# Probabilities times V: one fp32 product, or three fp16 products of high and low parts

### Which function is being tuned?

```python
q = einsum('bnd,hde->bhne', query, Wq) + bq
k = einsum('bmd,hde->bhme', key, Wk) + bk
v = einsum('bmd,hde->bhme', value, Wv) + bv
logits = einsum('bhne,bhme->bhnm', q / sqrt(dh), k) + mask_term
attn = softmax(logits, axis=-1)
ctx = einsum('bhnm,bhme->bhne', attn, v)      # the product that is changed
out = ctx_of_all_heads @ Wo + bo
```

### What was edited?

V and the transposed probabilities are no longer kept as one fp32 number but, in the same bytes, as an fp16 high part and an fp16 low part (V without the factor 64 of its projection, the probabilities times 64). The high part of a value is written by ScalarE, the low part by VectorE, which subtracts the high part from the PSUM value. For V this holds for every 125 x 512 piece, and the ring's bank is free after VectorE. For the probabilities ScalarE now makes the high parts of both transposed halves, and VectorE the low parts of both. Each V product becomes three fp16 products (high x high, high x low, low x high), so a step issues 9 matmuls where it issued 3 fp32 ones, the heads of the group still alternating fastest.

```diff
--- before.py
+++ after.py
@@ -211,8 +211,9 @@
 
 
         ptm = sb("ptm", [P, 2 * MT * G * S])
-        pt = ptm[0:MP, :].rearrange("p (b t g n) -> p b t g n", b=2, t=MT, g=G)
         half16 = ptm[:, :].bitcast(F16)
+        pt = half16[0:MP, :].rearrange("p (x b t g n) -> p x b t g n", x=2, b=2, t=MT, g=G)
+        v16 = v[:, :, :].rearrange("p m n -> p (m n)").bitcast(F16).rearrange("p (x m n) -> p x m n", x=2, m=MT)
         o0 = KT * M
         cT = half16[:, 0:2 * o0] if first else sb("cT", [P, 2 * o0], F16)[:, :]
         cT_hi = cT[:, 0:o0].rearrange("p (t m) -> p t m", t=KT)
@@ -303,7 +304,7 @@
 
         names = ["res_loaded", "xq_loaded", "ctx_loaded0", "ctx_loaded1", "ctx_loaded2", "mask_loaded",
                  "mask_ready", "scores_ready", "ttr_done",
-                 "exp_done", "tr_a", "tr_b", "pt_a", "pt_b", "pv_ready", "pv_saved", "rsum_done", "rT_ready",
+                 "exp_done", "tr_a", "tr_b", "pt_hi_a", "pt_hi_b", "pt_a", "pt_b", "v_hi_done", "pv_ready", "pv_saved", "rsum_done", "rT_ready",
                  "rT_saved", "bc_ready", "norm_done", "ao_hi_done", "ao_lo_done", "o_ready", "res_added",
                  "x_stats", "x_mv", "xn_pool", "xn_done", "f_stats", "f_mv", "fin_pool", "fin_step", "fin_dve",
                  "x_ready",
@@ -431,12 +432,14 @@
                             pe.wait_ge(s["pt_b"], PG * (g + 1))
                             if g >= 2:
                                 pe.wait_ge(s["pv_saved"], g - 1)
-                        for i in range(3 * k, 3 * k + 3):
-                            m, b = i // G, i % G
+                        for i in range(9 * k, 9 * k + 9):
+                            (m, x), b = divmod(i // G, 3), i % G
+                            p_part, v_part = ((0, 0), (0, 1), (1, 0))[x]
                             h = g * G + b
                             last = nc.tensor.matmul(ps_pv[b * DH:(b + 1) * DH, g % 2, 0:S],
-                                                    v[0:MP, m, h * DH:(h + 1) * DH], pt[:, g % 2, m, b, :],
-                                                    start=(m == 0), stop=(m == MT - 1),
+                                                    v16[0:MP, v_part, m, h * DH:(h + 1) * DH],
+                                                    pt[:, p_part, g % 2, m, b, :],
+                                                    start=(m == 0 and x == 0), stop=(m == MT - 1 and x == 2),
                                                     tile_position=(0, b * DH), skip_group_check=True)
                         if k == PG - 1:
                             last.then_inc(s["pv_ready"], 1)
@@ -592,8 +595,8 @@
                         act.wait_ge(s["ring_full"], r + 1)
                         if kind == "value":
                             m, c = j // L.vchunks, j % L.vchunks
-                            nc.scalar.activation(v[0:MP, m, c * 512:(c + 1) * 512], o[0:MP, :], ACT.Copy)\
-                                .then_inc(s["free_act"], 1)
+                            nc.scalar.activation(v16[0:MP, 0, m, c * 512:(c + 1) * 512], o[0:MP, :], ACT.Copy,
+                                                 scale=1.0 / WSCALE).then_inc(s["v_hi_done"], 1)
                         elif kind == "ctxT":
                             nc.scalar.activation(cT_hi[:, :, j * MP:(j + 1) * MP],
                                                  o[:, 0:KT * MP].rearrange("p (t n) -> p t n", t=KT), ACT.Copy)\
@@ -615,13 +618,15 @@
                             if step >= 2:
                                 u = step - 2
                                 g = u // PG
-                                act.wait_ge(s["tr_a"], u + 1)
                                 if u % PG == 0 and g >= 2:
                                     act.wait_ge(s["pv_ready"], g - 1)
-                                nc.scalar.activation(
-                                    pt[:, g % 2, 0:3, head_of(u, G) % G, tile_of(u, G) * ST:(tile_of(u, G) + 1) * ST],
-                                    ps_tr[0:MP, 0, 0:3 * ST].rearrange("p (t n) -> p t n", t=3), ACT.Copy)\
-                                    .then_inc(s["pt_a"], 1)
+                                cols = slice(tile_of(u, G) * ST, (tile_of(u, G) + 1) * ST)
+                                for half, (ready, saved) in enumerate((("tr_a", "pt_hi_a"), ("tr_b", "pt_hi_b"))):
+                                    act.wait_ge(s[ready], u + 1)
+                                    nc.scalar.activation(
+                                        pt[:, 0, g % 2, 3 * half:3 * half + 3, head_of(u, G) % G, cols],
+                                        ps_tr[0:MP, half, 0:3 * ST].rearrange("p (t n) -> p t n", t=3), ACT.Copy,
+                                        scale=WSCALE).then_inc(s[saved], 1)
                             if step < U:
 
                                 u = step
@@ -679,6 +684,12 @@
                         kind, j = jobs[r]
                         o = ps_ring[:, r % 4, :]
                         if kind == "value":
+                            dve.wait_ge(s["v_hi_done"], sum(k == "value" for k, _ in jobs[:r + 1]))
+                            m, c = j // L.vchunks, j % L.vchunks
+                            cols = slice(c * 512, (c + 1) * 512)
+                            nc.vector.scalar_tensor_tensor(out=v16[0:MP, 1, m, cols], in0=o[0:MP, :],
+                                                           scalar=1.0 / WSCALE, in1=v16[0:MP, 0, m, cols],
+                                                           op0=ALU.mult, op1=ALU.subtract).then_inc(s["free_dve"], 1)
                             return
                         if kind == "query":
                             dve.wait_ge(s["ring_full"], r + 1)
@@ -770,13 +781,14 @@
                             if 0 <= step - 2 < U:
                                 u = step - 2
                                 g = u // PG
-                                dve.wait_ge(s["tr_b"], u + 1)
-                                if u % PG == 0 and g >= 2:
-                                    dve.wait_ge(s["pv_ready"], g - 1)
-                                nc.vector.tensor_copy(
-                                    pt[:, g % 2, 3:6, head_of(u, G) % G, tile_of(u, G) * ST:(tile_of(u, G) + 1) * ST],
-                                    ps_tr[0:MP, 1, 0:3 * ST].rearrange("p (t n) -> p t n", t=3))\
-                                    .then_inc(s["pt_b"], 1)
+                                cols = slice(tile_of(u, G) * ST, (tile_of(u, G) + 1) * ST)
+                                for half, (high, saved) in enumerate((("pt_hi_a", "pt_a"), ("pt_hi_b", "pt_b"))):
+                                    dve.wait_ge(s[high], u + 1)
+                                    hi, lo = (pt[:, x, g % 2, 3 * half:3 * half + 3, head_of(u, G) % G, cols]
+                                              for x in range(2))
+                                    nc.vector.scalar_tensor_tensor(
+                                        out=lo, in0=ps_tr[0:MP, half, 0:3 * ST].rearrange("p (t n) -> p t n", t=3),
+                                        scalar=WSCALE, in1=hi, op0=ALU.mult, op1=ALU.subtract).then_inc(s[saved], 1)
                             if kv and step in (10, 20):
                                 nt = step // 10 - 1
                                 if nt == 0:
@@ -965,9 +977,7 @@
 
 def freed(jobs, r):
 
-    is_value = jobs[r][0] == "value"
-    count = sum((kind == "value") == is_value for kind, _ in jobs[:r + 1])
-    return ("free_act" if is_value else "free_dve"), count
+    return "free_dve", r + 1
 
 
 def flat(x):
```

### Where does the old version spend its time?

How to read it: one execution, slowest core, us unless ns; L and a number is a source line. 1 busy time by engine, 2 the same in 40 slices (tenths; PEclk the granted TensorE clock), 3 DMA queues, 4 the chain that set the end, 5 groups by cost and what they waited for, 6 DMA issues and landing times. The chain is left out here.

```text
span 2683.3 us, 41831 instructions
## 1 busy us (share of the span) xinstructions
PE 2514.9 (94%) x16188; PEld 1678.6 (63%) x16188; DVE 1519.5 (57%) x3150; ACT 1383.8 (52%) x2874; POOL 335.1 (12%) x628
## 2 busy tenths in 40 slices
PE   6899999999999999999986999999999999989999
PEld 4576676766767667676664666666666666644444
DVE  6464555655546555465555756757567575655332
ACT  5554545545546454464544756757567575621000
POOL 2103003030030300302102010101101011020000
PEclk9899999999999999999997999999999999989999
DMA  6100010000100001001201110101101011020001
GB/s 168 45 24 31 15 47 21 24 30 15 47 21 24 31 15 47 17 6 47 77 1 51 48 54 0 53 7 47 53 0 53 4 50 44 9 88 32 32 0 55
DMA packets 46016, 96.01 MB, mean 36 GB/s; under 512 B 7728, under 2 KB 13872, under 8 KB 43848
## 3 DMA queue, kind: packets, MB, share of 16 engines
q1 hardware_dynamic: 40152, 92.60, 10.7%
q10 hardware_dynamic: 5744, 1.61, 0.3%
HBM read 70.90 MB, written 23.30 MB: 35 GB/s over the span
## 5 line engine op out<-in xcount | busy, mean ns | idle before, releaser
L764 DVE CUSTOM_DVE_ANT_0 L_slots<-ps_ring,L_negmask 112x750 f32<-112x750 f32 x512 | 480.1, 939 | 339.8 <-PE ps_ring L412 335.7
L629 ACT ACTIVATE L_slots<-L_slots,L_mins 112x750 f32<-112x750 f32 x512 | 471.1, 920 | 157.8 <-DVE L_mins L764 155.5
L423 PE MATMUL ps_tr<-ident,L_slots 112*125 112x112 f32 x3072 | 423.7, 274 | 2.1 <-ACT L_slots L629 2.0
L423 PEld LDWEIGHTS ps_tr<-ident,L_slots 112*125 112x125 f32 x3072 | 399.2, 189 | 35.9 <-issue 11.7
L411 PE MATMUL ps_ring<-L_k_parts,L_qhi 128*112 128x375 f16 x1024 | 354.6, 348 | 51.7 <-issue 31.0
L437 PE MATMUL ps_pv<-L_ptm,L_v 125*64 125x224 f32 (+1 forms) x3072 | 374.4, 365 | 0.1
L588 ACT ACTIVATE L_qhi<-L_q 64x224 f16<-64x224 f32 (+1 forms) x512 | 198.3, 387 | 311.7 <-DVE L_q L686 306.9
L412 PE MATMUL ps_ring<-L_k_parts,L_qlo 128*112 128x375 f16 x1024 | 336.9, 329 | 0.0
L621 ACT ACTIVATE L_ptm<-ps_tr 125x336 f32<-125x336 f32 x512 | 228.5, 446 | 192.8 <-PE ps_tr L423 191.0
L703 DVE SCALAR_TENSOR_TENSOR L_k_parts<-ps_ring,L_bk,L_k_parts 64x375 f16<-64x375 f32 x384 | 233.7, 609 | 153.1 <-ACT L_k_parts L609 147.7
L776 DVE COPY L_ptm<-ps_tr 125x336 f32<-125x336 f32 x512 | 257.4, 503 | 39.0 <-PE ps_tr L423 38.9
(11 more groups left out here) (170 smaller groups left out, 3920.0 us busy)
## 6 DMA issues: line engine op xcount, KB each, us to landing
ctx_parts<-L_ptm SPq DMA_DIRECT2D x8, 1500.0 KB, 5.7
L_cT<-ctx_parts SPq DMA_DIRECT2D x8, 1500.0 KB, 9.3
L_k_parts<-in_ctx_dram SPq DMA_DIRECT2D x24, 448.0 KB
arena<-_ffn_expert_weights_dram SPq DMA_DIRECT2D x8, 1024.0 KB, 6.7
x_after<-L_xr SPq DMA_DIRECT2D x16, 448.0 KB, 3.1
L_mask_int<-in_mask_BxSxS_if_dram SPq DMA_DIRECT2D x8, 656.2 KB, 10.5
L_xq<-in_x_dram SPq DMA_DIRECT2D x8, 448.0 KB, 5.1
L_xr<-in_x_dram SPq DMA_DIRECT2D x8, 448.0 KB, 4.4
```

Of the source, the lines that this page charges most:

```text
L423: last = nc.tensor.transpose(ps_tr[0:MP, half, t * ST:(t + 1) * ST], slot(u)[:, m * MP:(m + 1) * MP], ident[0:ST, 0:ST])
L629: nc.scalar.activation(slot(u), slot(u), ACT.Exp, bias=mins[:, u:u + 1], scale=-1.0, accum_out=sums[:, tile_of(u, G), head_of(u, G):head_o ...
L764: nc.vector.tensor_tensor_reduce(out=slot(u).rearrange("p (c n) -> p c n", c=2), in0=ps_ring[0:ST, 2 * (u % 2):2 * (u % 2) + 2, 0:MC], in1 ...
```

### How long did it take before?

| | |
|---|---|
| time, median of 3 runs | 2689.41 us (2685.39 to 2693.18) |
| the profiled execution: its own time | 2685.01 us |
| its span in the profile | 2683.3 us |
| granted TensorE clock, mean | 0.97 of full speed |
| TensorE matmul busy | 2514.9 us (94%) |
| TensorE weight load busy | 1678.6 us (63%) |
| VectorE busy | 1519.5 us (57%) |
| ScalarE busy | 1383.8 us (52%) |
| GpSimd busy | 335.1 us (12%) |

### What was predicted before the run?

The prediction took VectorE as the limit at about 2.0 us a unit. Layer 0 (-52, -13, +26), layer 1 (+48, +12, -7) and the later last V piece (+11) sum to +25 us: 2714 us, between 2655 and 2795.

### Did it help?

The edit cost 1.7% of the run time.

| | before | after |
|---|---|---|
| time, median of 4 runs | 2687.4 us (2684.39 to 2693.18) | 2733.9 us (2726.82 to 2736.47) |
| span of the profiled execution | 2683.3 us | 2725.1 us |

The change makes the kernel slower: ratio 1.0166, 95% interval 1.0139 to 1.0193. The first row of the page after has each engine's busy time, share of the span and instructions; the others answer to the DVE rows of before.

What follows compares the result with a forecast made beforehand.

Steps and rivals of the forecast that it cites:

- The V products on TensorE: Nine fp16 products a step: about 0.42 us over four column groups (0.09 less), 0.62 us over two (0.28 less).
- Layer 0: Eight batches of layer 0: 26 units of each batch -52 us, six trailing steps -13, first six units +26.
- the first six units: Layer 0, start of each batch: units of about 1.45 us without the V product go to 2.0, +26 us.
- the gain of 0.28 in each of the six steps after the last unit: Layer 0, end of each batch: six trailing steps gain 0.28 us each, -13 us.
- VectorE as the new limit at 2.0 us in every unit: Both attention layers: minimum pass 0.94 us plus two subtractions make VectorE the limit at about 2.0 us a unit.
- A subtraction: VectorE eviction over 336 elements: about 0.57 us, taken from the 375-column row of 609 ns.
- The units ahead of the V products: Batch starts: layer 1's first ten units go from 1.4 to 2.0 us (+48), layer 0's first six from 1.45 (+26).
- The sum: Whole kernel: the terms of both layers and the later last V piece add up to +25 us, 2714 us.
- The other side, 2665 us if units go at 1.88 us: Both layers: subtractions overlap well, units take 1.88 us, layer 0 gains more, layer 1 loses little, 2665 us; faster 0.28.
- the last V piece: End of a batch: leaves through ScalarE and then VectorE, about 0.7 us later, 16 times, +11 us.

### Why the direction was right and the main cause was missed

The forecast was a kernel slower by 25 us, with the added evictions on VectorE as the cause; it came out slower by 46.5 us. The main cause of the slower time is that instructions were fetched again in every pass of layer 1's batch loop. Its code grew from 1597 to 1789 instructions on TensorE, and there were 53 instruction transfers of 16 KB in the stretch of six passes where there had been one. At the start of a pass TensorE then waited 6.11 us and 2.56 us, where it had waited 1.76 us once. With the same loop moved by 29 instructions (the aligned kernel), the changed kernel took 0.9981 (0.9955 to 1.0007) of the time before in place of 1.0166. In the single profiled executions it got back 26 of 42 us (spans of 2683.3 before, 2725.1 changed, 2698.8 aligned), so the fetch is the larger part of the loss by either measure, and all of it by the timed runs. The reverse holds too: the kernel before, with nothing changed but the place of that loop, took 1.0217 of its time (1.017 to 1.0264) and had 53 transfers too; the satisfied waits that moved the loop were about 10 of its 57 us.

The length of the loop does not decide by itself whether it is fetched again. The loop of 1597 instructions had one transfer around its six passes in its first place and with 53 when it lay 121 instructions later; the loop of 1789 had 53, and none when it lay 29 later. The jump back over it was made in every one of these passes, also in those without a transfer. What in the place decides, and why it is about nine transfers a pass, no run here shows.

Point by point:

- **The V products on TensorE: right.** Forecast were 0.62 us a step in layer 0 and 0.42 in layer 1, down from 0.90 and 0.51. Measured were 0.59 and 0.39.
- **Layer 0: right in sign and about in size.** Forecast was -39 us for its eight batches, measured -36.1 in the profile. With the change in layer 0 alone the kernel took 0.9861 of the time before (0.9837 to 0.9886). Inside the sum two misses offset each other: in a middle batch the first six units lost 0.30 us each (1.34 to 1.64), not 0.55, and the gain of 0.28 in each of the six steps after the last unit did not show (that stretch took 104.6 us, before 104.1).
- **VectorE as the new limit at 2.0 us in every unit: mis-sized, and true only of the units ahead of the V products.** A subtraction was taken as 0.57 us from a 375-column one; it took 0.50, and two in a row 0.92. VectorE then needs 1.81 us a unit, TensorE's own scores, transposes and products need as much, and a steady unit of layer 1 got faster (1.87 on average against 1.93), not slower. Layer 0's units, at 2.02 to 2.04, are held by TensorE's sum alone.
- **The units ahead of the V products: right in sign and engine, forecast too large.** Layer 1's first ten were forecast to go from 1.4 to 2.0 us. Its units 6 to 10 went from 1.34 to 1.72, units 2 to 6 from 1.44 to about 1.86, and TensorE's transposes wait for VectorE's subtraction there (0.18 us a unit in the aligned kernel). When both engines evicted only a third of the transposed probabilities in the aligned kernel, they went to 1.42 and 1.50, and the six passes took 675.5 us, as in the kernel before. So the 40.7 us that the aligned kernel still loses in these passes come with the added evictions; part of them comes by way of the clock, as the last point says.
- **The sum: its cause was not the measured one.** It was +25 us, measured +46.5. Without the fetch the kernel stands at 0.9981, so the terms forecast, all taken together, gave nothing rather than +25 (in the one profiled execution, +15.5). The fetch, which no term named, gave the loss. The size of the result says nothing for the sum: that 2733.9 us came near the forecast 2714 is luck.
- **The other side, 2665 us if units go at 1.88 us:** layer 1's steady units did go at 1.87, and still the aligned kernel was by its median no faster than before. A pass of it is 6.8 us longer than before. The unit stage accounts for 2.7 of them (56.3 against 53.6 us). Behind it, the output and value products at the lower clock take 3.2 us more, the next batch's first scores at the lower clock 0.6, and TensorE's wait ahead of them 0.7 (2.48 against 1.76; the last V piece now leaves through ScalarE and then VectorE, forecast at 0.7); the shorter V products at the batch's end give about 0.5 back. So 3.8 of the 6.8 us are the clock, for which the forecast had no term. The two rows are one pass of the kernel before and one of the aligned kernel (window, length, busy of PE, PEld, DVE, ACT, POOL, then clock, DMA share and GB/s). Three of the aligned kernel's ten executions, at a mean granted clock of 0.965 to 0.968 in place of 0.957 to 0.959, took 2676 to 2682 us against 2696.87 before; what decides between the two was not settled.

```profile
1710.00:1822.00 112.00, 105.67 (x768) 73.11 (x767) 72.17 (x155) 73.17 (x156) 10.36 (x24) 0.98 0.11 32
```

```profile
1690.00:1809.00 119.00, 109.18 (x866) 76.54 (x865) 88.17 (x194) 82.55 (x188) 10.16 (x24) 0.94 0.10 28
```

The largest part of the fetch's price goes when the loads beside it are moved. In the profiled executions the fetch costs 4.9 us a pass (six passes 745.8 against 716.3 us). With layer 1's 2.1 MB of loads for the next batch moved from the pass's start to its twelfth unit, the six passes took 725.6 us, which is 3.4 us a pass less, the changed kernel stood at 1.0049 of the time before in place of 1.0166, and TensorE's second wait, of about 3 us, was gone. The first, of 6 us, stayed. Part is the clock. After the wait of 6 us the granted clock is at half (0.50) while the first scores and transposes run, as these windows of the kernel after show:

```profile
1570.00:1575.00 5.00, 3.81 (x12) 2.25 (x12) 1.90 (x4) 1.05 (x3) 0.00 (x0) 0.50 1.05 332
1575.00:1580.00 5.00, 2.12 (x9) 1.79 (x9) 1.34 (x3) 1.68 (x4) 0.00 (x0) 0.50 0.68 218
1580.00:1585.00 5.00, 4.74 (x24) 3.85 (x23) 4.09 (x10) 4.08 (x10) 0.00 (x0) 0.67 0.00 2
```

The aligned kernel, which fetches nothing, also runs its first scores at the lower level (0.50 from 1687.7 to 1689.7 us), one every 0.31 us after its wait of 2.48 us. Over the six passes TensorE was at the lower level for 99 us in the changed kernel and for 80 in the aligned one, so by an estimate from these two the clock is at most 10 of the 29.5 us between them. No run separates the two: with the loads moved the time at the lower level fell as well, to 70 us, and a kernel with the later loads and no fetch was not run.

### What carries over to other kernels?

When a change adds instructions inside a hardware loop, count the instructions of the loop on each engine, and look at the instruction queue of the trace before: where it is silent over many passes, as here (one transfer from 1560 to 2280 us), there is something to lose. Here 192 instructions more brought 53 transfers, and 29 instructions of padding ahead of the loop took them away again. Splitting an fp32 product into three fp16 ones pays where TensorE holds the step and the heads share the array only in pairs (layer 0 alone: 0.9861), and not where the added high and low evictions then hold up the units ahead of the products (layer 1: its six passes 40.7 us longer with the fetch gone). A forecast that adds up unit times has no term for the clock, and here by the estimate above more than half of those 40.7 us (3.8 of 6.8 a pass) were lost to TensorE's lower level.

### What was not expected of the hardware?

- The place of a loop in the program was worth about 2% (ratio 1.0217 for the kernel before with the loop moved, the waits that moved it included): 8.9 us in each pass.
- Three fp16 products of 224 columns in four column groups take less than one fp32 one: nine took 0.39 us where three fp32 ones took 0.51.
- A subtraction with an fp16 output over 336 elements took 501 ns, like the plain fp32 copy (503 ns), while one of 375 elements took 609.
- TensorE's clock was granted less in layer 1 also where nothing was fetched. After an idle time of 2.6 us the aligned kernel ran its value products at the lower level for a while (first row: TensorE, 1894 to 1904 us), where the kernel before, at the same place (second row), kept the full clock after an idle time as long (2.55 us). Why was not settled.

```profile
1894.00:1904.00 10.00, 7.45 (x37) 0.83 0.00 0
```

```profile
1904.00:1914.00 10.00, 7.45 (x47) 1.00 0.00 0
```
